# Neighbourhood attention: softmax row sums taken from the exponential, inverted per row and turned together with the last head

**Trace summary.** The page is one execution under the profiler, slowest core; times in us unless marked ns, Lnnn a source line. Parts: engine busy times, 40 slices in busy tenths (PEclk is TensorE's granted clock), DMA queues, the critical chain, the costliest instruction groups (busy, mean ns, idle before and its releaser), DMA issues. The chain is left out here.

```text
span 2741.8 us, 93584 instructions
## 1 busy us (share of the span) xinstructions
PE 2408.7 (88%) x37584; PEld 1488.3 (54%) x37584; DVE 1770.1 (65%) x5444; ACT 1655.9 (60%) x3262; POOL 456.0 (17%) x458
## 2 busy tenths in 40 slices
PE   4889899898739999999976879999999999999955
PEld 3666666666513333333322227777777777777731
DVE  3666666666556888888842237777777776777722
ACT  3777777777536666666641226666666666666610
POOL 4122221111001121212221001111111111111100
PEclk8999999999959999999995789999999999999976
DMA  5322232222210111111118872334343333333369
GB/s 110 98 79 80 76 89 71 64 70 72 64 46 33 39 61 55 62 58 43 46 54 180 232 181 79 103 97 107 97 107 97 104 99 98 102 98 107 90 200 338
DMA packets 349358, 266.40 MB, mean 97 GB/s; under 512 B 102898, under 2 KB 312435, under 8 KB 347315
## 3 DMA queue, kind: packets, MB, share of 16 engines
q1 hardware_dynamic: 337362, 235.46, 30.8%
q0 software_dynamic: 2880, 16.78, 2.6%
q10 hardware_dynamic: 8704, 8.39, 0.9%
HBM read 147.50 MB, written 113.11 MB: 95 GB/s over the span
## 5 line engine op out<-in xcount | busy, mean ns | idle before, releaser
L1523 DVE COPY wf<-ps_w 128x512 f32<-128x512 f32 x1024 | 659.0, 686 | 272.0 <-PE ps_w L1417 266.8
L1488 ACT COPY wf<-ps_w 128x512 f32<-128x512 f32 x1024 | 572.3, 592 | 333.5 <-PE ps_w L1414 333.4
L1434 PE MATMUL ps_y<-wf,u_w 128*32 128x128 f32 x16384 | 554.1, 276 | 0.2 <-issue 0.2
L697 PE MATMUL ps_f<-h_sb,w2t 128*128 128x512 f32 x1024 | 513.1, 621 | 20.1 <-ACT h_sb L763 20.1
L1434 PEld LDWEIGHTS ps_y<-wf,u_w 128*32 128x32 f32 x16384 | 417.8, 110 | 54.2 <-issue 1.2
L763 ACT ACTIVATE h_sb<-ps_h 128x512 f32<-128x512 f32 x512 | 278.7, 594 | 157.4 <-PE ps_h L690 157.4
L1414 PE MATMUL ps_w<-v_w,mst 54*128 54x128 bf16 x4096 | 331.2, 219 | 6.9 <-ACT wf L1488 1.3
L1417 PE MATMUL ps_w<-v_w,mst 51*128 51x128 bf16 x4096 | 331.2, 219 | 0.0
L407 ACT ACTIVATE a_prob<-a_neg,a_nmax 128x308 f32<-128x308 f32 x512 | 285.5, 558 | 63.6 <-DVE a_nmax L460 63.5
L1414 PEld LDWEIGHTS ps_w<-v_w,mst 54*128 54x128 bf16 x4096 | 230.5, 95 | 142.2 <-ACT wf L1488 96.0
L401 ACT COPY a_prob_t<-a_ps_t 128x384 f32<-128x384 f32 x512 | 241.4, 472 | 94.6 <-PE a_ps_t L325 94.6
(11 more groups left out here) (206 smaller groups left out, 3010.9 us busy)
## 6 DMA issues: line engine op xcount, KB each, us to landing
prod_d<-y_sb SPq DMA_DIRECT2D x128, 256.0 KB, 2.2
sig_d<-spec SPq DMA_DIRECT2D x16, 1024.0 KB, 11.1
a_sig<-sig_d SPq DMA_DIRECT2D x64, 256.0 KB, 3.4
y_t<-prod_d SPq DMA_DIRECT2D x256, 64.0 KB, 2.8
inv_d<-g_sb SPq DMA_DIRECT2D x128, 128.0 KB, 2.8
g_in<-inv_d SPq DMA_DIRECT2D x16, 1024.0 KB, 7.4
a_v_win<-v_d SPq DMA_DIRECT2D x256, 55.0 KB
a_x_tok<-in_x POOLq DMA_DIRECT2D x32, 256.0 KB, 4.0
```

What stands on the lines that cost most here:

```text
L697: pe.matmul(ps_o[h][:, :], w2t[:, c, :], h_sb[u % 4][:, :], start=(c == 0), stop=(c == CHUNKS - 1)).then_inc(h_used, 1)
L1434: mm = pe.matmul(ps_y[q][32 * j:32 * j + 32, (s % 4) * 128:(s % 4 + 1) * 128], by, wf[u % 2][:, col:col + 2, :], start=(c == 0), stop=(c = ...
L1488: nc.scalar.copy(wf[u % 2][:, 0:128, EG * g:EG * g + EG], bank(n, 0)[:, :].rearrange("p (e c) -> p c e", e=EG)).then_inc(p_copied, 1)
L1523: dve.tensor_copy(wf[u % 2][:, 128:256, EG * g:EG * g + EG], bank(n, 1)[:, :].rearrange("p (e c) -> p c e", e=EG)).then_inc(q_copied, 1)
```

**Old kernel.**

| stretch of the span, us | PE busy | DVE busy | ACT busy | POOL busy | granted clock |
|---|---|---|---|---|---|
| 0 to 30 | 7.92 | 11.79 | 7.22 | 21.00 | 0.92 |
| 30 to 60 | 20.78 | 9.70 | 13.86 | 12.41 | 0.74 |
| 60 to 80 | 14.42 | 8.13 | 10.17 | 2.13 | 0.83 |
| 200 to 300 | 91.48 | 69.37 | 76.95 | 23.16 | 1.00 |
| 600 to 700 | 88.20 | 65.40 | 74.39 | 13.27 | 1.00 |
| whole span, 2741.8 | 2408.7 | 1770.1 | 1655.9 | 456.0 | 0.938 |

**Reference program.**

```python
# _gn: group norm, 32 groups;  x = x + _L0_conv_ref(_gn(x), ...)
def _L0_conv_ref(x, w_qkv, b_qkv, rpb, w_proj, b_proj):
    B, H, W, C = x.shape
    nh, k = (4, 7)
    d = C // nh
    qkv = x @ w_qkv + b_qkv
    q, kt, v = jnp.split(qkv, 3, axis=-1)
    q = q.reshape(B, H, W, nh, d) * d ** (-0.5)
    ...
    kn = kt[:, idx_h][:, :, :, idx_w]
    vn = v[:, idx_h][:, :, :, idx_w]
    scores = jnp.einsum('bxyhd,bxiyjhd->bxyhij', q, kn)
    scores = scores + jnp.transpose(bias, (1, 2, 0, 3, 4))
    attn = jax.nn.softmax(scores.reshape(B, H, W, nh, k * k), axis=-1)
    attn = attn.reshape(B, H, W, nh, k, k)
    out = jnp.einsum('bxyhij,bxiyjhd->bxyhd', attn, vn)
    return out.reshape(B, H, W, C) @ w_proj + b_proj
# then: t + attn/FFN block of _ln_t(t), and t + spectral filter of _ln_t(t)
```

**Patch.** ScalarE's exponential also writes the sum of each row and head (`accum_out`). VectorE inverts those 128x4 sums, GpSimd spreads them over 128 columns (`widen`), and TensorE turns the spread tile in a fourth 128-column block behind the last head's three. The 12 matmuls against ones go, and so does the 128x128 reciprocal of PSUM. VectorE instead of ScalarE copies the last head (now 128x512, with the turned inverses). The items move ahead of head 2's turn, and on ScalarE ahead of the exponential of head 1. GpSimd adds the residual's bias one tile later. The items are also planned anew (one group of rows later in the loop, at most one projection a tile), 8 buffers hold x instead of 4, VectorE fills a third of the bias table and normalises the first two chunks, and the setup waits are split up.

```diff
-    PRE = [("x", X) for X in range(ROWS)] + [("g", 0)] + [(w, X) for X in range(2) for w in "qkv"]
+    PRE = [("x", X) for X in range(ROWS)] + [("g", 0), ("k", 0), ("q", 0), ("k", 1), ("v", 0), ("v", 1), ("q", 1)]
 
     def items(T):
         G, tc = T // ACROSS, T % ACROSS
-        if G == 0:
-            plan = [("q", 2), ("k", 2), ("v", 2), ("q", 3), ("k", 3), ("v", 3), ("q", 4), ("k", 4), ("v", 4), ("x", 8), ("x", 9)]
-            return plan[3 * tc:3 * tc + 3]
-        plan = []
-        if G + 4 < CHUNKS:
-            plan += [[(w, G + 4)] for w in "qkv"]
-        else:
-            plan += [[], [], []]
-        if G < 4:
-            plan += [[("x", 8 + 2 * G), ("x", 9 + 2 * G)] + ([("g", 1)] if G == 3 else [])]
-        elif G + 12 < CHUNKS:
-            plan += [[("x", G + 12)] + ([("g", (G + 12) // ROWS)] if (G + 13) % ROWS == 0 else [])]
-        else:
-            plan += [[]]
-        return plan[tc]
+        if tc < 3:
+            return [("vqk"[tc], G + 2)] if G + 2 < CHUNKS else []
+        if G < 3:
+            return [("x", ROWS + 2 * G), ("x", ROWS + 2 * G + 1)]
+        X = G + ROWS + 3
+        if X >= CHUNKS:
+            return []
+        return [("x", X)] + ([("g", X // ROWS)] if X % ROWS == ROWS - 1 else [])
...
-        x_tok = ring(sb, "x_tok", 4, [128, 4, C])
+        x_tok = ring(sb, "x_tok", 8, [128, 4, C])
...
-        prob_t = ring(sb, "prob_t", 2, [128, HEADS, PARTS * 128])
+        prob_t = ring(sb, "prob_t", 2, [128, (HEADS * PARTS + 1) * 128])
...
-        rs, o_t = sb("rs", [128, C]), sb("o_t", [128, C])
+        sums, rs, o_t = ring(sb, "sums", 2, [128, HEADS]), sb("rs", [128, HEADS]), sb("o_t", [128, C])
+        rs_w = ring(sb, "rs_w", 2, [128, C])
...
         def item_bank(n):
-            return ps_s[n % 4] if n < len(PRE) else ps_i
+
+            if n < len(PRE) - 3:
+                return ps_s[n % 4]
+            return {len(PRE) - 3: ps_t[0], len(PRE) - 2: ps_t[1]}.get(n, ps_i)
 
         def item_before(n):
 
-            return n - 4 if n < len(PRE) else n - 1 if n > len(PRE) else None
+            return n - 4 if n < len(PRE) - 3 else n - 1 if n >= len(PRE) else None
+
+        def head_t(p, g, c):
+
+            at = (g * PARTS + c) * 128
+            return prob_t[p][:, at:at + 128]
...
                 if 1 <= T <= TILES:
                     for w, X in items(T - 1):
                         if w == "v":
                             store_v(X)
+                if T < TILES:
+                    window(T)
+                    load_res(T)
...
             def normalise(X):
                 xs, b = xt[image(X) % 2][:, cols(X)], image(X)
-                pool.wait_ge(gn_done, b + 1)
+                pool.wait_ge(gn_stats, 3 * b + 3)
                 pool.tensor_scalar(xs, xs, gm[b % 2][:, :], gr[b % 2][:, :], ALU.subtract, ALU.mult).then_inc(normed, 1)
 
             def more_x(X):
-                if X < CHUNKS:
-                    pool.wait_ge(turned, X - 3)
+
+                if X % 2 == 1 and X < CHUNKS:
+                    pool.wait_ge(turned, X - 7)
+                    load_x(X - 1)
                     load_x(X)
 
+            def widen(T):
+                pool.wait_ge(inverted, T + 1)
+                if T >= 2:
+                    pool.wait_ge(p_turned, HEADS * (T - 1))
+                pool.tensor_copy(rs_w[T % 2][:, :].rearrange("p (h d) -> p h d", h=HEADS),
+                                 rs[:, :].rearrange("p (h a) -> p h a", a=1).to_broadcast([128, HEADS, HD])).then_inc(widened, 1)
+
             pool.memset(fill[:, :], NEG).then_inc(cleared, 1)
-            for X in range(4):
+            for X in range(ROWS):
                 load_x(X)
-            pool.memset(ones[:, :], 1.0).then_inc(cleared, 1)
-            pool.memset(bias[:, :, :, :].rearrange("p n h k -> p (n h k)"), NEG).then_inc(cleared, 1)
+            pool.memset(bias[:, 3:9, :, :].rearrange("p n h k -> p (n h k)"), NEG).then_inc(cleared, 1)
             for p in range(2):
                 for h in range(HEADS):
                     pool.memset(prob[p][h][:, KEYS:], 0.0).then_inc(cleared, 1)
-            for X in range(4, 12):
+            for X in range(ROWS, 2 * ROWS):
                 more_x(X)
-            for X in range(4):
-                normalise(X)
-            pool.wait_ge(set_up, 5)
-            for T in range(TILES):
-                if T == 0:
-                    normalise(4)
-                if T % ACROSS == 2 and T // ACROSS + 5 < CHUNKS:
-                    normalise(T // ACROSS + 5)
-                pool.wait_ge(res_loaded[T % 3], 16 * (T // 3) + 16)
-                pool.tensor_tensor(res[T % 3][:, :], res[T % 3][:, :], bp[:, :], ALU.add).then_inc(res_done, 1)
-                for w, X in items(T):
-                    if w == "x":
-                        more_x(X + 4)
+            normalise(2)
+            pool.wait_ge(set_up, 8)
+            for T in range(TILES + 1):
+                if T >= 1:
+                    widen(T - 1)
+                    t = T - 1
+                    pool.wait_ge(res_loaded[t % 3], 16 * (t // 3) + 16)
+                    pool.tensor_tensor(res[t % 3][:, :], res[t % 3][:, :], bp[:, :], ALU.add).then_inc(res_done, 1)
+                if T < TILES:
+                    if T % ACROSS == 1 and T // ACROSS + 3 < CHUNKS:
+                        normalise(T // ACROSS + 3)
+                    for w, X in items(T):
+                        if w == "x":
+                            more_x(X + 8)
...
             def turn(T, h):
-                n = HEADS * T + h
-                pe.wait_ge(expd, n + 1)
-                if n >= 2:
-                    pe.wait_ge(pt_done, n - 1)
+                pe.wait_ge(expd, HEADS * T + h + 1)
+                if h >= 2:
+                    pe.wait_ge(pt_done, 3 * T + h - 1)
+                elif T == 0:
+                    pe.wait_ge(by_act, ROWS + 1 + h)
+                elif h == 0:
+                    pe.wait_ge(pt_done, 3 * T)
+                else:
+                    pe.wait_ge(last_put, T)
                 for c in range(PARTS):
                     mm = pe.transpose(ps_t[h % 2][:, c * 128:(c + 1) * 128], prob[T % 2][h][:, c * KP:c * KP + 128], ident[:, :])
+                if h == 3:
+                    pe.wait_ge(widened, T + 1)
+                    mm = pe.transpose(ps_t[h % 2][:, PARTS * 128:], rs_w[T % 2][:, :], ident[:, :])
                 mm.then_inc(p_turned, 1)
 
             def weigh(T):
-                pe.wait_ge(pt_done, HEADS * T + HEADS)
+                pe.wait_ge(pt_done, 3 * T + 3)
+                pe.wait_ge(last_put, T + 1)
                 pe.wait_ge(v_in[T % 3], 48 * (T // 3) + 48)
                 if T >= 1:
                     pe.wait_ge(y_done, T)
                 for c in range(PARTS):
                     n = min(KP, KEYS - c * KP)
                     for g in range(HEADS):
-                        pe.matmul(ps_o[g * HD:(g + 1) * HD, 0:128], v_win[T % 3][0:n, c, g * HD:(g + 1) * HD],
-                                  prob_t[T % 2][0:n, g, c * 128:(c + 1) * 128], start=(c == 0), stop=(c == PARTS - 1))
-                for c in range(PARTS):
-                    n = min(KP, KEYS - c * KP)
-                    for g in range(HEADS):
-                        mm = pe.matmul(ps_o[g * HD:(g + 1) * HD, 128:256], ones[0:n, :],
-                                       prob_t[T % 2][0:n, g, c * 128:(c + 1) * 128], start=(c == 0), stop=(c == PARTS - 1))
+                        mm = pe.matmul(ps_o[g * HD:(g + 1) * HD, 0:128], v_win[T % 3][0:n, c, g * HD:(g + 1) * HD],
+                                       head_t(T % 2, g, c)[0:n], start=(c == 0), stop=(c == PARTS - 1))
                 mm.then_inc(weighted, 1)
 
             def project(T):
                 pe.wait_ge(mixed, T + 1)
...
+            pe.wait_ge(ident_in, 16)
+            for n in range(ROWS):
+                item(n)
+            pe.wait_ge(loaded, 16 * 7)
+            pe.wait_ge(set_up, 5)
             pe.matmul(ps_o[:, 0:C], bv_w[:, :], wp[:, :], start=True, stop=True).then_inc(bv_put, 1)
-            for n in range(len(PRE)):
+            for n in range(ROWS, len(PRE)):
                 item(n)
-            pe.wait_ge(set_up, 5)
+            pe.wait_ge(cleared, 2 + 2 * HEADS)
+            pe.wait_ge(set_up, 8)
             n = len(PRE)
             for T in range(TILES + 3):
                 if T < TILES:
...
                     turn(T - 1, 1)
                 if 0 <= T - 3:
                     project(T - 3)
-                if 0 <= T - 1 < TILES:
-                    turn(T - 1, 2)
                 if T < TILES:
                     for _ in items(T):
                         item(n)
                         n += 1
                 if 0 <= T - 1 < TILES:
+                    turn(T - 1, 2)
                     turn(T - 1, 3)
                 if 0 <= T - 2 < TILES:
                     weigh(T - 2)
...
                 act.wait_ge(p_turned, HEADS * T + h + 1)
                 if T >= 2:
```

(125 more changed lines are left out.)

5 lines of the change are left out of this document (1 added, 4 removed).

**Forecast.** It took a ring of waits through three engines to bound the attention loop, no engine being full: 2751.8 less 115 us (0.9 us over 128 tiles) less 10 us at the start gives about 2627 us, range 2585 to 2690.

**Outcome.** New time over old: 0.9395, so faster.

The kernel after takes 2586.04 us (median of 4 runs, 2584.3 to 2590.6), against 2753.16 us for the kernel before in the same four rounds. The ratio is 0.9395, with a 95% interval of 0.9378 to 0.9413: faster by 167.1 us.

A forecast was written before the change was run, and what follows sets the result against it.

The forecast's parts named there:

- two links of a chain of waits: Attention loop: sum matmuls (0.86 us a tile) and the 128x128 reciprocal (0.95 us a tile) would leave the chain setting the pace.
- the ring through weighing, sums, reciprocal, first exponential and turn of head 3: Attention loop: waits through three engines, also including mix, first shift and head 1's copy, said to set about 4.9 us a tile.
- The pace: Attention loop: a tile would fall to 4.3 to 4.4 us, 0.9 us less over 128 tiles, 115 us.
- 0.6 us of waits: Attention loop: waits between in-order engines, expected to leave a tile at 4.3 to 4.4 us despite lower floors.
- TensorE's work of 3.7 to 3.8 us: Attention loop: TensorE's floor per tile without the sums, down from 4.5 us.
- The ring alone: Attention loop: the chain of waits by itself would fall by 1.8 us to some 3.1 to 3.4 us a tile.
- ScalarE's load: Attention loop: ScalarE's floor per tile, 3.9 us minus 0.47 us for a lost copy, plus reading four accumulators.
- The start: Start and first tiles: earlier work and fewer items, TensorE working only 43 of the first 80 us, would give 10 us.
- The way to the slower side: Attention loop: exponentials 0.5 us longer each and GpSimd's inverses late, above 5.3 us a tile, about 2770 us; slower chance 0.03.

**Why the prediction was right in direction, and where it fell short.**

The forecast was 2627 us, 125 us less, from 115 us in the loop (0.9 us a tile, to 4.3 to 4.4 us) and 10 us at the start. Measured were 2586 us and 167 us less. That the time still lies in the stated range is a matter of 1 us.

In what follows an item is the piece of work for later rows that most tiles carry: an x transpose, or a q, k or v projection. TensorE and ScalarE work on every item, VectorE on x, q and k items. A ring is a chain of waits that closes after one tile, so its length is the time of a tile.

**The main cause is as forecast: two links of a chain of waits went.** The row-sum matmuls on TensorE and the 128x128 reciprocal on VectorE (952 ns) stood between the weighing of one tile and the next tile's turns. With the two left out of the kernel before, and nothing else changed, it fell from 2744.5 to 2614.1 us, 130.4 us of the 167. With the sums alone put back into the kernel after, it went to 2665.9 us.

**That these are links, and not load, is shown.** TensorE was busy 88.9 and VectorE 65.3 of 100 us before; taking the sums from TensorE alone gained 42.6 us, taking the reciprocal from VectorE alone 59.5 us, both together 130.4 us. The Trainium skill, page "Perfetto Trace Analysis", section "Identifying the Most-Contended Engine", says to optimize the engine with the highest occupancy first, and judges TensorE by its FLOP rate (MFU) and by the busy share of its weight loads instead of the busy share of its matmuls. The loads of weights were 65.5 of 100 us here, level with VectorE's busy time and below ScalarE's 76.2, and the two engines that gave the time were not ScalarE. Its section "Optimization Strategy" says to find the gaps on an engine and what ends them. The trace agrees: VectorE's gaps ahead of the reciprocal were 108.6 us, and the sum matmuls ended them.

**The step that missed: one ring was named where there were three.** The prediction knew only the ring through weighing, sums, reciprocal, first exponential and turn of head 3. Behind each x, q or k item a second one set the pace: ScalarE's half of the item, placed after the third exponential, VectorE's half, reciprocal, mix, first shift, exponentials. With the sums left out of the kernel before, the tiles behind those items stayed at 5.12, 5.25 and 5.29 us; only the one behind a v item, which has no part on VectorE, fell from 4.90 to 4.24 us. So the sums without the rest of the change were worth less than claimed. A third ring lay below: a projection in TensorE's queue held up the turn of head 3. With the reciprocal alone left out, that turn began 2.93 to 3.00 us after the scores behind a projection and 2.53 us after them otherwise, and the tiles took 4.81 to 4.87 us against 4.44 us. The change in the items' order, which the prediction gave no gain, takes the items out of both rings: with the items in their old place the kernel after took 2660.8 us, 75 us more. Of that, 0.3 us a tile is the projection ahead of the turn of head 3 (4.29 us behind v items), and a further 0.6 to 0.7 us behind x, q and k items is the second ring, with the copy of head 3 on VectorE in it.

**The pace was mis-sized.** In place of 4.3 to 4.4 us a tile it is 4.00 us, against 5.14 us before in the repeating pattern ((5.12 + 5.25 + 5.29 + 4.90) / 4). The forecast put 0.6 us of waits on top of TensorE's work of 3.7 to 3.8 us; TensorE is busy 97 of 100 us instead, which leaves 0.1 us a tile. Its other sizes were off the other way, each towards a smaller gain. The sums cost the pace 0.66 us, not their busy time of 0.86 us. The ring alone falls to 3.78 us with both links out, not to 3.1 to 3.4 us, since the turn and copy of head 0 close it without the reciprocal. ScalarE's load, put at 3.9 less 0.47 us and an unpriced cost of the four sums, is 3.8 us a tile, because each sum costs 0.09 us. So the loads and the ring came out above what was put for them, the waits on top far below, and the two partly cancel.

**The start was mis-sized.** 10 us were forecast for the start and the first tiles. The first scores come 7.8 us earlier, and the first 21 intervals take 36.1 us less (139.4 to 103.3 us), of which the pace explains 23.9 us (21 x 1.14 us). The other 12.2 us come with the lighter plan of items and the earlier work. Together that is 20 us. The last tiles drain 4.8 us sooner. No run tells these parts further apart.

**The way to the slower side was real but did not occur.** It named GpSimd blocked behind the residual's load, and half a microsecond for each sum. The sums cost 0.09 us each. The blocking alone would have sufficed: with the bias of the same tile added ahead of the spreading, the kernel took 3030.2 us, 7.67 us a tile. As written, the bias is added one tile late and behind the spreading, and the spread tile is ready 1.2 us before TensorE takes it.

**ScalarE is nearly full and not what sets the pace.** It is busy 95.6 of 100 us after, but tiles at the end of the loop, which carry no item, take the same 4.00 us with ScalarE busy 26.87 and TensorE 26.98 of 30 us.

**What to carry to other kernels.**

Before an operation is priced as "on the path", look for every ring that closes at the same place: here the VectorE reciprocal had two predecessors, and which one ended last changed from tile to tile. Leave a suspected link out of the kernel before at no cost and read the interval between two like events, tile kind by tile kind; what does not move is held by another ring, and what falls by the same step in every kind of tile shares the link. On an engine that works in order, look also at what stands ahead of the link in its queue: here a projection, ahead of the turn that the ring waits for. On an engine that works in order, put what others wait for ahead of what waits for a transfer, and let the latter be one tile late.

**What the runs showed of the hardware beyond that.**

- The exponential with a sum along the row writes it in a second instruction. The groups of the kernel after between 400 and 450 us:

```profile
L431 ACT ACTIVATE a_prob<-a_neg,a_nmax 128x308 f32<-128x308 f32 x51 | 28.0, 552 | 0.0
...
L431 ACT ACTIVATION_READ_ACCUMULATOR a_prob<-a_neg,a_nmax 128x1 f32 x50 | 9.6, 193 | 0.0
```

  It is recorded with 193 ns but overlaps the exponential. From the start of an exponential to the start of the copy behind it took 0.46 us before (lines below) and 0.55 us after (425.73 to 426.28), so a sum costs 0.09 us.

```profile
424.31 0.55 ACT L407 ACTIVATE a_prob<-a_neg,a_nmax 128x308 f32<-128x308 f32 x1 [0.37 <-DVE a_nmax L460]
...
424.77 0.46 ACT L401 COPY a_prob_t<-a_ps_t 128x384 f32<-128x384 f32 x1
```

  The Trainium skill, page "ScalarE activation tables: per-element evaluation and per-set limits", section "What a function is on this engine", says that the accumulator output adds the results along the free dimension; the trace agrees, with the one read per exponential.
- The 12 sum matmuls, which the page has as 24 rows and 0.86 us busy a tile, lengthen the tile by 0.66 us, in the kernel before (behind v items) as in the kernel after: the rows last 277 ns each and overlap.
- A reciprocal of 128x4 elements takes 177 ns on VectorE, one of 128x128 from PSUM 952 ns.
- With the bias first, TensorE waits for the late spread. Between 300 and 500 us it was busy 138.3 of 200 us at a mean granted clock of 0.82, against 192.0 us and 1.00 in the kernel after. Six transposes took 1.54 us at 404.52 us where they take 0.88 us in the kernel after. So part of the 7.67 us a tile is clock.
